# Reordering the start-up of a fused cross-attention and feed-forward kernel: W_v's split, the second and third groups' transposes, statistics, ones rows, a bias product and the maxima's transfer

### What is the reference?

```python
def layernorm(x):
    m, v = mean(x, -1), var(x, -1)
    return (x - m) / sqrt(v + 1e-5)

def xattn(q, ctx):                      # 16 heads of 16
    Q, K, V = heads(q @ w_q.T + b_q), heads(ctx @ w_k.T + b_k), heads(ctx @ w_v.T + b_v)
    attn = softmax(Q @ K.T / 4)
    return merge(attn @ V) @ w_o.T + b_o

def ffn(x):                             # 256 -> 1024 -> 256
    y = relu(x @ W_fc.T)**2 @ W_proj.T
    # five steps of mem = 0.9*mem + y - (mem > 1); the result is the share of steps with mem > 1
    return spikes(y)

x = x + xattn(layernorm(x), ctx)
out = x + ffn(layernorm(x))
```

### What was edited?

The high part of W_v is made at quarter -15 (before -13), its low part too (before -12). The first transposes of the second group move from -10 to -8, where they stand behind the first scores; the third group's layer norm moves from -6 to -2 and its transposes from -4 to 0. The statistics of batches 4 to 7 move from -9 to -5, their deviations from -8 to -4, the ones rows of K's third buffer from -6 to -2. The bias product moves from -1 to 1, its sum from 0 to 2 and the addition of the bias to X from 1 to 3. The maxima rows of the first two batches are sent from ScalarE's queue, right behind the copy. The filling matmuls ahead of the second group's scores are left out.

```diff
-    T_V, T_XB = -10, 1
+    T_V, T_XB = -10, 3
...
-    LEAD_X, LEAD_QK = [0, -2], [0, 1]
-    T_STATS1, T_DEV1, T_ONES, T_WO = [-17, -9, 2, 5], [-15, -8, 6], [-10, -6], -2
+    LEAD_NORM, LEAD_XT, LEAD_QK = [0, -2, -4], [0, -4, -4], [0, 1]
+    T_STATS1, T_DEV1, T_ONES, T_WV, T_WO = [-17, -5, 2, 5], [-15, -4, 6], [-10, -2], -15, -2
...
-                if n is not None:
+                if n is not None and n >= GB:
                     sp.wait_ge(mcopy_done, n + 1)
...
-                    ones_of_k(2, (v_c, 1))
+                    ones_of_k(2, (dev1_done, 3))
...
-                g = lead_at(u, T_XT, LEAD_X)
+                g = lead_at(u, T_XT, LEAD_XT)
...
                     copy(m_rows[:, n % 2, :], p_t_bf[0:PARTS * H, 0:S]).then_inc(mcopy_done, 1)
-                g = lead_at(u, T_NORM1, LEAD_X)
+                    if n < GB:
+                        act.wait_ge(mcopy_done, n + 1)
+                        act.dma_start(Q[ROWS:ROWS_M, 0, :, S * n:S * (n + 1)], m_rows[:, n % 2, :]).then_inc(mrow_in, 16)
+                g = lead_at(u, T_NORM1, LEAD_NORM)
...
-                if u == T_QK[0]:
+                if u == T_WV:
                     split_hi("v", 0)
...
-                if u == T_WO + 2:
+                if u == T_WO + 4:
                     dve.wait_ge(bias_o_in, 16)
...
-                g = lead_at(u, T_XT + 1, LEAD_X)
+                g = lead_at(u, T_XT + 1, LEAD_XT)
...
-                if u == T_QK[0] + 1:
+                if u == T_WV:
                     split_lo("v", 0)
...
-                if u == T_WO + 1:
+                if u == T_WO + 3:
                     pe.wait_ge(w_in["o"], 16)
...
-                    if g and u < T_G[0] and not any(group_at(u, t) is not None for t in (*T_QK, T_V)):
+                    if g > 1 and u < T_G[0] and not any(group_at(u, t) is not None for t in (*T_QK, T_V)):
                         warm(WARM)
...
-                g = lead_at(u, T_XT, LEAD_X)
+                g = lead_at(u, T_XT, LEAD_XT)
```

### What did one profiled run look like?

The page is one execution under the profiler, slowest core; times in us unless marked ns, Lnnn a source line. Parts: engine busy times, 40 slices in busy tenths (PEclk is TensorE's granted clock), DMA queues, the critical chain, the costliest instruction groups (busy, mean ns, idle before and its releaser), DMA issues.

```text
span 262.6 us, 6268 instructions
## 1 busy us (share of the span) xinstructions
PE 237.2 (90%) x2388; PEld 220.5 (84%) x2388; DVE 188.2 (72%) x368; ACT 150.1 (57%) x294; POOL 134.3 (51%) x209
## 2 busy tenths in 40 slices
PE   6669789977779799999999999999899999999990
PEld 6569579976769799999999999999799999999980
DVE  5478877879597674768896889787969848753516
ACT  3654646546574857485748574757566566345430
POOL 6548537779568364636583658375545615020000
PEclk9979999999999999999999999999999999999998
DMA  6693605642341404130414040514010010010111
GB/s 201 190 349 101 171 15 177 151 122 79 85 109 38 121 25 123 43 100 25 122 42 142 22 122 2 146 32 113 2 42 4 0 44 0 2 41 0 44 40 40
DMA packets 22398, 21.19 MB, mean 81 GB/s; under 512 B 3040, under 2 KB 22112, under 8 KB 22368
## 3 DMA queue, kind: packets, MB, share of 16 engines
q1 hardware_dynamic: 22368, 20.79, 27.3%
HBM read 7.47 MB, written 2.10 MB: 36 GB/s over the span
## 4 chain that ended last, share of the span: by engine, by line
PE 74%; DVE 18%; issue 4%; ACT 2%; POOL 1%; POOLq 0%; DVEq 0%
PE p_y L907 19%; PE p_g L825 6%; PE p_mm L825 6%; PE p_g L826 5%; PE p_g L827 5%; PE p_mm L826 5%; PE p_mm L827 5%; PE p_s L1014 4%; PE p_st L870 4%; PE p_t L834 3%; DVE row_max L722 3%; PE p_o L1036 2%; PE p_st L866 2%; PE p_o L1038 2%; DVE prob L781 2%
## 5 line engine op out<-in xcount | busy, mean ns | idle before, releaser
L907 PE MATMUL p_y<-w_proj_raw,h_act 128*128 128x256 f32 x240 | 58.8, 384 | 0.0
L422 POOL TENSOR_TENSOR prob<-prob 128x512 f16<-128x512 f32 x32 | 38.7, 1208 | 37.8 <-ACT prob L506 37.8
L722 DVE TENSOR_REDUCE row_max<-p_s 128x4 f32<-128x512 f32 x52 | 35.6, 684 | 17.9 <-PE p_s L1014 17.2
L506 ACT ACTIVATE prob<-p_st 128x512 f32<-128x512 f32 x64 | 38.1, 595 | 16.4 <-PE p_st L866 8.3
L907 PEld LDWEIGHTS p_y<-w_proj_raw,h_act 128*128 128x128 f32 x240 | 43.2, 190 | 4.6
L825 PE MATMUL p_g<-x_hi,w_fc_hi 128*128 128x256 f32 x128 | 39.3, 307 | 0.0
L826 PE MATMUL p_g<-x_lo,w_fc_hi 128*128 128x256 f32 x128 | 36.1, 282 | 0.0
L827 PE MATMUL p_g<-x_hi,w_fc_lo 128*128 128x256 f32 x128 | 36.1, 282 | 0.0
L546 ACT ACTIVATE h_act<-p_g 128x512 f32<-128x512 f32 x32 | 19.0, 595 | 29.1 <-PE p_g L827 29.1
L781 DVE TENSOR_TENSOR prob<-prob 128x512 f16<-128x512 f32 x32 | 26.7, 834 | 0.0
L825 PEld LDWEIGHTS p_g<-x_hi,w_fc_hi 128*128 128x128 f32 x128 | 24.3, 190 | 0.3
(11 more groups left out here) (131 smaller groups left out, 629.1 us busy)
## 6 DMA issues: line engine op xcount, KB each, us to landing
K<-parts SPq DMA_DIRECT2D x42, 128.0 KB, 2.4
Q<-parts SPq DMA_DIRECT2D x42, 128.0 KB, 2.4
ctx_raw<-ctx_t SPq DMA_DIRECT2D x8, 256.0 KB, 2.5
out<-X SPq DMA_DIRECT2D x7, 256.0 KB, 2.1
X<-x SPq DMA_DIRECT2D x1, 1024.0 KB, 7.4
w_fc_raw<-wfc_t SPq DMA_DIRECT2D x1, 1024.0 KB, 9.4
w_proj_raw<-wproj_t SPq DMA_DIRECT2D x1, 1024.0 KB, 8.3
X<-x SPq DMA_DIRECT2D x2, 256.0 KB, 3.6
```

What stands on the lines that cost most here:

```text
L422: nc.gpsimd.tensor_tensor(prob_lo[:, i % PB, :], prob[:, i % PB, :], prob_hi[:, i % PB, :], ALU.subtract).then_inc(plo_pool_done, 1)
L506: nc.scalar.activation(prob[:, i % PB, :], p_st[:, :], ACT.Exp, scale=SCALE).then_inc(exp_done, 1)
L722: nc.vector.tensor_reduce(row_max[:, n % 3, HQ * q:HQ * (q + 1)], scores(i), AX.X, ALU.max).then_inc(max_done, 1)
L907: return nc.tensor.matmul(y_bank(g, k), h_act[:, buf, j, S * k:S * (k + 1)], W_raw["proj"][:, 2 * i + j, :], start=2 * i + j == 0 and (k = ...
```

### How fast was the old version?

| what | value |
|---|---|
| time, median of 3 | 266.59 us (266.25 to 266.8) |
| profiled execution: its time / its span | 264.44 us / 262.6 us |
| TensorE busy | 237.2 us, 90% |
| VectorE, ScalarE, GpSimd busy | 188.2, 150.1, 134.3 us |
| TensorE busy in 0 to 8, 8 to 16, 16 to 24, 24 to 32, 32 to 40 us | 4.77, 5.58, 7.09, 6.55, 6.48 us |
| VectorE busy in the same stretches | 4.21, 4.24, 7.04, 6.37, 5.90 us |
| granted TensorE clock in the same stretches | 1.00, 0.97, 0.82, 1.00, 1.00 |
| TensorE busy in 40 to 48, 80 to 100 us | 8.00, 18.45 us |

### What did the forecast say?

The first 50 us, where TensorE waits in turns for VectorE, ScalarE and transfers, were taken to bound the gain: -2.2 - 2.6 + 1.2 - 0.2 = -3.8 us, predicting 262.9 us, range 260.8 to 266.0.

### What happened to the run time?

Run time went up by 0.96%.

The changed kernel takes 268.17 us (median of 7 runs, 267.11 to 269.47) against 266.56 us before (median of 7): ratio 1.0096, interval 1.0065 to 1.0128. It is slower by about 1%. The profiled execution took 267.11 us, with a span of 265.2 us.

The account below looks back on a forecast made before the run.

Parts of the forecast that it names:

- everything follows at a fixed distance: After the first 50 us, TensorE 90% busy: time won before the first transposed scores should reach the end nearly whole.
- W_v's split ahead of K gains 2.2 us: First group's V product: its 2.2 us wait for W_v's low part goes, the product following the Q product at once.
- The statistics still stand ahead of the fourth maximum: VectorE's nearly full queue up to the fourth maximum: moved statistics still precede it, so 2.2 us and not more.
- The bias product out of the way gains 2.6 us: Directly ahead of the first transposed scores: 1.5 us wait for the V remainder and 1.1 us product both go.
- 1.2 us are given back: First quarters' scores: bias product and third group's transposes stand there, second maxima's transpose waits for the shared bank; about +1.2 us.
- Sent from ScalarE's queue, the maxima rows leave 2 us earlier: Start-up: rows copied at 29.84 us, sent at 31.82 us; ScalarE's queue takes that 2 us away, keeping them off the path.
- Giving up the fills wins 0.2 us: Second group's scores: five fills of 0.42 us go, winning little since scores wait for the 0.60 us exponential; 0.2 us.
- The way to slower: First quarters: TensorE idles without fills, its clock falls, second batch's maxima come late; 267.8 us, slower with chance 0.10.

### Why was the prediction wrong?

The forecast was 262.9 us, 3.7 us faster (its terms add up to -3.8 us, which makes 262.8 us); measured were 268.17 us, 1.0096 of before.

**The main cause of the slowdown is one number of the program that seemed to belong to the start-up: GpSimd's addition of the bias to X, moved from quarter 1 to quarter 3 in every group.** In the second group it then starts just ahead of VectorE's multiply of two SBUF operands, which takes 1.49 us instead of 0.51 us. In the last two groups it no longer stands in front of GpSimd's own multiply, which so starts just ahead of VectorE's subtraction (1.49 and 1.56 us instead of 1.04 and 0.76 us), and the addition itself falls beside the spike count (1.23 and 1.22 us instead of 0.97 us). The exponentials of ScalarE fall back by 1.0, 0.7 and 1.0 us at these three places. Put into the kernel before alone, it made the kernel slower by 0.7% (268.24 against 265.74 us, ratio 1.0069); taken back out of the changed kernel for all groups but the first, it brought the ratio from 1.0096 to 1.0018. In the middle groups nothing is lost: between 80 and 180 us none of VectorE's multiplies, subtractions and spike counts is longer than before by more than 0.01 us, and from 100 to 180 us TensorE is busy for 19.9 us of 20 or more.

Step by step:

- *After the start-up the kernel is 90% busy and "everything follows at a fixed distance", so the change acts on the first 50 us only.* This is the step that failed. The prediction named the bias product among the moves, and put the addition that hangs on it at nothing; it looked only at the first group. A start time in this program holds for all groups. The sum lacked a term of +0.7 to +0.8%, about 2 us. And 90% is an average: at the first of the three places, 62 to 70 us, TensorE was busy for only 4.67 us of 8 in the kernel before, so a delay of VectorE could reach it. The distance does hold where the addition stays: with W_v's split alone it was 1.17 to 1.20 us from the first to the 57th exponential.
- *W_v's split ahead of K gains 2.2 us.* Near in size: alone it gained 1.0%, 2.5 us (263.19 against 265.71 us). The reason was only half right, and the match in size is in part luck. The wait of the V product is gone, but VectorE's first masked copies of Q then take 2.5 us instead of 1.35 us. They now start 0.3 us ahead of GpSimd's 2 us fill of the ones rows, which is the likely cause; no run took the fill away. The trace shows the work moved forward by 1.2 us, 0.9 us at the last exponential, and the rest stays open.
- *The statistics still stand ahead of the fourth maximum, so they change nothing.* Wrong. They were moved from ahead of VectorE's second set of masked copies to directly ahead of that maximum, where TensorE waits 2.0 us, and is busy for 1.60 us in 4.4 us instead of 3.14 us. The maximum came at 26.69 us, against 26.66 us before. The statistics' old place did not come free either: four masked copies now run there beside two instructions of GpSimd and take 3.09 us instead of 1.64 us. TensorE's granted clock then fell to 0.55, that is mostly 1.2 GHz, and the V product of the second group took 2.7 us instead of 1.7 us. With the statistics back (and the addition too) the ratio went from 1.0018 to 0.9939, and that trace has a clock of 1.00 in the stretch. This ate most of what W_v's split had won.
- *The bias product out of the way gains 2.6 us, and 1.2 us are given back since the second maxima's transpose must wait for a shared bank.* Both the wait and the product are gone from ahead of the first transposed scores, which started 1.3 us earlier in spite of the lower clock. But the lead was down to 0.14 us at the third exponential. That is close to the 1.2 us that were to be given back, by another mechanism: the transposes had been read out of the bank by 38.6 us, and the transpose of the maxima at 39.31 us waited for GpSimd's split of them, which ended at 39.25 us. The split needs the eighth maximum, and that one did not come earlier: VectorE ran it at 36.08 us after, 35.83 us before. Nor did these moves gain where the clock was high: with addition and statistics back the third exponential was 1.16 us earlier than before, and with W_v's split alone 1.17 us. So the gain was there at one point of the path and gone at the next, which the sum didn't follow.
- *Sent from ScalarE's queue, the maxima rows leave 2 us earlier and stay off the path.* They left 1.9 us earlier, and issuing them held ScalarE for 1.34 us, with VectorE idle for 2.48 us behind the delayed high part of W_fc. With them back on SyncE's queue the kernel took 265.16 us against 265.86 us, with overlapping intervals: the move gains nothing that can be seen, and whether it costs is open.
- *Giving up the fills wins 0.2 us.* Putting them back into the changed kernel took 269.57 us (1.0122 of before), so they explain nothing; 0.2 us is too small to be seen in these runs.
- *The way to slower: without fills TensorE idles in the first quarters, its clock falls, 267.8 us.* The number lies close to the measured 268.17 us, and that is luck. The clock did fall, but at about 29 us, ahead of the place of the fills; from 34 us it was 1.00, and the start-up ended level. The loss came from 62 us on.

The books in ratios: W_v alone 0.9904; with the other moves of the start-up but without the late addition and the late statistics 0.9939, where the forecast's terms would give some 0.986; with the late statistics 1.0018; with the late addition too 1.0096. So the bias product's move, the rows and the fills, forecast at -1.6 us together, gained nothing that can be seen (0.9939 against 0.9904, within the uncertainty). Whether the ones rows, moved away from the masked copies of Q, would let W_v's split gain more is open.

### What carries over to other kernels?

A start number that serves all periods must be priced in all of them: for each engine that is moved, ask beside which instructions of its neighbour it will now run, in each stage, and not only where the move was meant. Work that is moved must land where the engine that waits for it has other work. Here statistics that still stood "ahead of the same maximum" opened an idle stretch of TensorE, which was followed by a low clock, so that it was paid twice. Test a bundle of moves one by one: here a single one of them was 1% faster alone, and the bundle 1% slower.

### What did the runs show of the hardware?

In these traces contention between VectorE and GpSimd appears as a longer busy time, not as a wait: the multiply of two SBUF operands took 1.49 us beside an addition of 1.27 us, against 0.51 us. Two masked copies of Q, one tensor input each, took 2.52 us beside a fill that only writes (1.96 us), against 0.41 us each elsewhere in the kernel before; that the fill is the cause is likely and not tested.

A small transfer (12 KB) held ScalarE for 1.34 us when issued from its queue, and 0.73 us the second time; on SyncE's queue a transfer of the same size took 0.85 us to issue.

A single execution of this kernel is uncertain by some 2 us: 25 runs of the kernel before on one chip spread from 264.24 to 268.59 us. The two slowest had the lowest mean granted clocks, 0.970 and 0.971, but the clock is not all of it: 17 runs with clocks of 0.985 to 0.987 still spread from 264.24 to 266.17 us. The six runs with W_v's split alone lay within 1.0 us, at 0.992 to 0.997.
